# Segment sums of payload rows: five chunks are placed in PSUM by registers and added at once

## What was changed

The ring has four lots (two in the old ring, two more in memory that is free at this time), so the one-hots are built two batches ahead. PSUM has four places of two banks each, one for half a batch. Five neighbouring chunks touch at most five neighbouring blocks; VectorE computes once, for each chunk, the column at which its block lies in the place. TensorE loads these columns into registers, twenty for two batches, and accumulates each product there onto zeros; ScalarE writes the zeros. VectorE adds all five blocks of a place to `att` in one instruction of 5 x 129 columns. The filler product is gone, and the comparison reads its row of numbers from SBUF instead of PSUM.

```diff
--- before.py
+++ after.py
@@ -56,7 +56,13 @@
 AGW = D + ATTN + 1
 SW = D + 1
 EPS = 1e-5
-BANKS = 5
+HALFB = BT // 2
+LOTS = 4
+AHEAD = LOTS // 2
+WSTEP = 171
+WSPAN = 1024
+WFREE = 4 * HALFB
+FIRSTS = -(-CHUNKS // 8) * 8
 GD = 4
 GLO = P // GD
 GRP = NB * GLO
@@ -152,6 +158,8 @@
         q_f = arena[:, A_Q:A_Q + NB * ATTN]
         qst = q_f.rearrange("p (b a) -> p b a", a=ATTN)
         onehot = oh_f[:, 0:RING * P].rearrange("p (k s) -> p k s", k=RING)
+        more_oh = arena[:, A_HT:A_HT + RING * P].rearrange("p (k s) -> p k s", k=RING)
+        more_pay = arena[:, A_HT + RING * P:A_HT + RING * (P + PAY)].rearrange("p (k w) -> p k w", w=PAY)
         identb = sb("identb", [P, P], BF16)
         meta_s = sb("meta_s", [P, CHUNKS + 2 * BT, 2])
         idx_d = sb("idx_d", [P, EC])
@@ -167,7 +175,10 @@
         padidx = sb("padidx", [P, NB], I32)
         zt, pr = zpr[:, 0], zpr[:, 1]
 
-        pos = sb("pos", [P, EC])[:, :]
+        pos_w = sb("pos", [P, FIRSTS + 2 * BATCHES])
+        pos = pos_w[:, 0:EC]
+        places = pos_w[0:1, 0:CHUNKS].bitcast(I32)
+        firsts = pos_w[0:1, FIRSTS:FIRSTS + 2 * BATCHES].bitcast(I32)
         sc = sb("sc", [P, BT])
         wexp = sb("wexp", [P, BT])
         mrun = sb("mrun", [P, 1])
@@ -245,6 +256,20 @@
         def g3(v):
             return v.rearrange("p (b d) -> p b d", b=GB)
 
+        def lot_hot(h):
+            lot = slice(h % 2 * BT, h % 2 * BT + BT)
+            return (onehot, more_oh)[h // 2][:, lot, :]
+
+        def lot_pay(h):
+            lot = slice(h % 2 * BT, h % 2 * BT + BT)
+            return (ring[:, :, D:ROW], more_pay)[h // 2][:, lot, :]
+
+        def pay_in(h, use):
+            return use * 16 + 16 + (16 * (SCAT_TURNS + 1) if h < 2 else 0)
+
+        def place(j):
+            return ps[:, j * WSPAN:j * WSPAN + HALFB * WSTEP].rearrange("p (s w) -> p s w", w=WSTEP)[:, :, 0:SW]
+
         xn1 = big[:, 0:NP].rearrange("p (b d) -> p b d", d=D)
         aggT = big[:, NP:2 * NP]
         acc_a = big[:, 0:NB * AGW].rearrange("p (b d) -> p b d", d=AGW)
@@ -354,10 +379,10 @@
                  "bn_ac bn_bias bn_w l1_mm l1_relu n3_o n3_T n3_hs n3_st "
                  "n4_in n4_m n4_T n4_Tc n4_mm n4_h n4_st n4_meanc "
                  "n5_sT n5_sTc n5_m n5_msg n5_T n5_Tc n5_rz n5_rza n5_nn n5_npre n5_n n5_hn n5_hnT n5_out n5_st "
-                 "s_var s_std s_root s_rooted s_idx s_hold s_ps s_free").split()
+                 "s_var s_std s_root s_rooted s_idx s_hold s_ps s_free w_clear").split()
         S = {n: sem(n) for n in names}
-        s_pay = [sem(f"s_pay{i}") for i in range(2)]
-        s_oh = [sem(f"s_oh{i}") for i in range(2)]
+        s_pay = [sem(f"s_pay{i}") for i in range(LOTS)]
+        s_oh = sem("s_oh")
 
         s_row = [sem(f"s_row{i}") for i in range(ADEEP * BT)]
         s_win = sem("s_win")
@@ -423,7 +448,7 @@
             return 16 * uses
 
 
-        PS0 = [0, CHUNKS]
+        PS0 = [(LOTS - 2) * BT, CHUNKS + (LOTS - 2) * BT]
 
         def free(eng, n, bt, deep=2):
 
@@ -487,11 +512,13 @@
             for k in range(ADEEP * BT):
                 sp.wait_ge(s_row[k], row_base(k, 0))
             pl = payload.rearrange("(c p) w -> p c w", p=P)
-            with sp.Fori(0, TURNS) as turn:
-                for h in range(2):
-                    free(sp, 0, turn * 2 + h)
-                    sp.dma_start(ring[:, h * BT:(h + 1) * BT, D:ROW],
-                                 pl[:, bass.ds(turn * RING + h * BT, BT), :]).then_inc(s_pay[h], 16)
+            with sp.Fori(0, BATCHES // LOTS) as turn:
+                for h in range(LOTS):
+                    bt = turn * LOTS + h
+                    free(sp, 0, bt, LOTS)
+                    if h == 2:
+                        sp.wait_ge(S["added"], 1)
+                    sp.dma_start(lot_pay(h), pl[:, bass.ds(bt * BT, BT), :]).then_inc(s_pay[h], 16)
 
             kt = ky_table.rearrange("(b p) d -> p b d", p=P)
             with sp.Fori(0, NG) as t:
@@ -858,6 +885,21 @@
 
             regs = [dve.alloc_register(f"dve_blk{k}") for k in range(BT)]
 
+            def chunk_places():
+
+                dve.wait_ge(S["s_idx"], 2 * SCAT_TURNS + 2)
+                rows_ = blk_s[0:1, :].rearrange("p (b s) -> p b s", s=BSTRIDE)
+                first2 = firsts.rearrange("p (b q) -> p b q", q=2)
+                for q in range(2):
+                    chain(v.tensor_scalar(first2[:, :, q], rows_[:, :, q * HALFB], float(NB - HALFB), None, ALU.min))
+                to = places.rearrange("p (b q k) -> p b q k", q=2, k=HALFB)
+                for q in range(2):
+                    chain(v.tensor_tensor(to[:, :, q, :], rows_[:, :, q * HALFB:(q + 1) * HALFB],
+                                          first2[:, :, q].unsqueeze(2).to_broadcast([1, BATCHES, HALFB]), ALU.subtract))
+                to = places.rearrange("p (t j k) -> p t j k", j=4, k=HALFB)
+                for j in range(4):
+                    chain(v.tensor_scalar(to[:, :, j, :], to[:, :, j, :], float(WSTEP), float(j * WSPAN), ALU.mult, ALU.add))
+
             def blocks(table, bt, count=BT):
 
                 dve.load(regs[:count], table[0:1, bass.ds(bt * BSTRIDE, count)])
@@ -987,45 +1029,48 @@
                 split(xn1[:, t * GB:(t + 1) * GB, :], hsp[:, t * GB:(t + 1) * GB, :, :], g3(aggT[:, 0:GW]))\
                     .then_inc(S["hsp"], 1)
                 dve.wait_ge(S["hsp"], t + 1)
+            chunk_places()
             by_src()
             dve.wait_ge(S["t_mm"], 2 * NB)
             chain(v.memset(att[:, :], 0.0))
             chain(v.tensor_scalar(col[:, 1:2], r_("eps"), 1.0, None, ALU.add))
-            dve.sem_inc(S["s_free"], BANKS)
+            dve.sem_inc(S["s_free"], WFREE)
 
 
             def p_hot(bt, h, use):
 
-                dve.wait_ge(s_pay[h], use * 16 + 16 + 16 * (SCAT_TURNS + 1))
-                lot = slice(h * BT, (h + 1) * BT)
-                chain(v.tensor_copy(meta_s[:, bass.ds(bt * BT, BT), :], ring[:, lot, 2 * D + 1:ROW]))
-                v.tensor_tensor(onehot[:, lot, :], over(iota_ps[:, 0:P], BT),
-                                along(meta_s[:, bass.ds(bt * BT, BT), 0], P), ALU.is_equal).then_inc(s_oh[h], 1)
-
-            def p_sums(bt, h, bs, chunks_):
-                for k in chunks_:
-                    bank = (1 + (h * BT + k) % BANKS) * 512
-                    dve.wait_ge(S["s_ps"], product(0, bt, k))
-                    dve.wait_ge(S["s_free"], bt * BT + (BANKS + k))
-                    a = att3[:, bass.ds(bs[k], 1), :].rearrange("p a d -> p (a d)")
-                    v.tensor_tensor(a, a, ps[:, bank:bank + SW], ALU.add).then_inc(S["s_free"], 1)
-
-
-            p_hot(0, 0, 0)
-            with dve.Fori(0, TURNS - 1) as turn:
-                chain.loop(turn, 2)
-                for h in range(2):
-                    bt = turn * 2 + h
-                    bs = blocks(blk_s, bt)
-                    p_sums(bt, h, bs, range(0, BT // 2))
-                    p_hot(bt + 1, 1 - h, turn + h)
-                    p_sums(bt, h, bs, range(BT // 2, BT))
-            chain.end(TURNS - 1)
-            p_hot(BATCHES - 1, 1, TURNS - 1)
-            for h in range(2):
-                bt = BATCHES - 2 + h
-                p_sums(bt, h, blocks(blk_s, bt), range(0, BT))
-            dve.wait_ge(S["s_free"], BANKS + CHUNKS)
+                dve.wait_ge(s_pay[h], pay_in(h, use))
+                chain(v.tensor_copy(meta_s[:, bass.ds(bt * BT, BT), :], lot_pay(h)[:, :, D + 1:PAY]))
+                v.tensor_tensor(lot_hot(h), over(c_("iota", 0, P), BT),
+                                along(meta_s[:, bass.ds(bt * BT, BT), 0], P), ALU.is_equal).then_inc(s_oh, 1)
+
+            def p_sum(bt, h, q, first):
+
+                j = (h * 2 + q) % 4
+                dve.wait_ge(S["s_ps"], product(0, bt, q * HALFB + HALFB - 1))
+                dve.wait_ge(S["s_free"], bt * BT + (q * HALFB + WFREE))
+                a = att3[:, bass.ds(first, HALFB), :]
+                v.tensor_tensor(a, a, place(j), ALU.add).then_inc(S["s_free"], HALFB)
+
+            def p_turn(turn, last):
+
+                dve.load(regs[:2 * LOTS], firsts[:, bass.ds(turn * 2 * LOTS, 2 * LOTS)])
+                bs = [dve.snap(r, min_val=0, max_val=NB - HALFB) for r in regs[:2 * LOTS]]
+                for h in range(LOTS):
+                    bt, then = turn * LOTS + h, h + AHEAD
+                    p_sum(bt, h, 0, bs[2 * h])
+                    if not (last and then >= LOTS):
+                        p_hot(bt + AHEAD, then % LOTS, turn + then // LOTS)
+                    p_sum(bt, h, 1, bs[2 * h + 1])
+
+            for h in range(AHEAD):
+                p_hot(h, h, 0)
+            with dve.Fori(0, BATCHES // LOTS - 1) as turn:
+                chain.loop(turn, LOTS)
+                p_turn(turn, False)
+            chain.end(BATCHES // LOTS - 1)
+            p_turn(BATCHES // LOTS - 1, True)
+            dve.wait_ge(S["s_free"], WFREE + CHUNKS)
 
 
             chain(v.tensor_copy(deg[:, :], att3[:, :, D]))
```

(35 more changed lines are left out.)

## The program it belongs to

```python
n = x.shape[0]
src = edge_index[0]
sums = jax.ops.segment_sum(edge_attr, src, num_segments=n)
cnt = jax.ops.segment_sum(jnp.ones((edge_attr.shape[0],), edge_attr.dtype), src, num_segments=n)
```

## The kernel as it stood

| | us |
|---|---|
| median of 3 runs | 5186.5 |
| the profiled execution's own time | 5195.33 |
| its span in the profile | 5193.4 |
| busy in the span: TensorE | 3357.9 (65%) |
| busy in the span: VectorE | 2899.6 (56%) |
| busy in the span: ScalarE | 1120.5 (22%) |
| busy in the span: GpSimd | 1783.6 (34%) |
| mean granted TensorE clock | 0.829 of full speed |

### One profiled run, no edit

The page is one execution under the profiler, slowest core; times in us unless marked ns, Lnnn a source line. Parts: engine busy times, 40 slices in busy tenths (PEclk is TensorE's granted clock), DMA queues, the critical chain, the costliest instruction groups (busy, mean ns, idle before and its releaser), DMA issues.

```text
span 5193.4 us, 70078 instructions
## 1 busy us (share of the span) xinstructions
PE 3357.9 (65%) x18583; PEld 2280.0 (44%) x18623; DVE 2899.6 (56%) x6801; ACT 1120.5 (22%) x2397; POOL 1783.6 (34%) x1964
## 2 busy tenths in 40 slices
PE   0030555567986666656777777775552999559985
PEld 0020333333444444445666666664331555435553
DVE  8998999940006666655666666665557000440026
ACT  0001555510000000023444444443221000200013
POOL 3777777776000000006777777770000000000000
PEclk9999755589998999876777777776665999779998
DMA  4332677799973333202222222232000666046620
GB/s 109 98 109 73 229 249 251 244 248 245 201 162 93 93 93 93 73 32 67 75 74 74 74 74 74 75 72 20 11 7 25 215 199 192 0 150 202 199 84 22
DMA packets 674619, 607.50 MB, mean 117 GB/s; under 512 B 347482, under 2 KB 611839, under 8 KB 668040
## 3 DMA queue, kind: packets, MB, share of 16 engines
q1 hardware_dynamic: 284804, 303.11, 20.2%
q10 hardware_dynamic: 317828, 158.22, 11.6%
q0 software_dynamic: 71936, 145.53, 10.4%
HBM read 370.25 MB, written 159.44 MB: 102 GB/s over the span
## 4 chain that ended last, share of the span: by engine, by line
PE 43%; DVE 30%; issue 14%; DVEq 6%; DMA 4%; ACT 2%; POOL 0%; ACTq 0%; SPq 0%; POOLq 0%
PE ps L1710 15%; PE ps L1853 7%; PE ps L1744 6%; PE ps L1787 5%; DVE arena L851 3%; DVE big L851 3%; DMA att<-atab 3%; DVE arena L1070 3%; DVEq L863 3%; PE ps L1617 2%; PE ps L1609 2%; DVE arena L773 2%; PE ps L1832 2%; PE ps L1602 1%; DVE att L1011 1%
## 5 line engine op out<-in xcount | busy, mean ns | idle before, releaser
L552 POOL DMA_INDIRECT arena<-ky_table,idx x590 | 575.3, 975 | 1283.6 <-issue 1239.4
L605 POOL DMA_INDIRECT payload<-arena,sidx x830 | 809.6, 975 | 259.2 <-issue 188.1
L1787 PE MATMUL ps<-arena 128*128 128x129 f32 x1760 | 420.0, 341 | 211.1 <-DVE att L1011 197.9
L1710 PE MATMUL ps<-arena 128*128 128x385 bf16 (+1 forms) x2450 | 422.6, 328 | 56.4 <-DVE st L1269 32.4
L1744 PE MATMUL ps<-att,arena 128*128 128x512 bf16 (+1 forms) x1872 | 405.8, 375 | 65.0 <-DMA att<-atab 61.5
L1787 PEld LDWEIGHTS ps<-arena 128*128 128x128 f32 x1760 | 296.7, 211 | 338.3 <-DVE att L1011 253.3
L1710 PE MATMUL ps<-arena,big 128*128 128x385 bf16 (+1 forms) x2352 | 402.7, 326 | 0.0
L1011 DVE TENSOR_TENSOR att<-att,ps 128x129 f32 x880 | 254.4, 289 | 247.3 <-issue 78.8
L1112 DVE TENSOR_TENSOR big<-big,ps 128x193 f32 x792 | 282.1, 356 | 192.1 <-PE ps L1853 98.2
L1602 PE MATMUL ps<-cst,arena 128*128 128x128 f32 (+1 forms) x588 | 131.9, 385 | 367.4 <-DVE arena L773 118.7
L1853 PE MATMUL ps<-arena 128*128 128x193 f32 x1180 | 365.6, 460 | 1.8 <-DVE big L1112 1.6
(11 more groups left out here) (309 smaller groups left out, 5091.4 us busy)
## 6 DMA issues: line engine op xcount, KB each, us to landing
arena<-atab SPq DMA_DIRECT2D x98, 800.0 KB
atab<-att ACTq DMA_DIRECT2D x49, 1568.0 KB, 5.9
big<-atab SPq DMA_DIRECT2D x98, 768.0 KB
arena<-payload SPq DMA_DIRECT2D x88, 655.0 KB
arena<-in_edge_attr SPq DMA_DIRECT2D x83, 640.0 KB
payload<-arena,sidx POOLq DMA_INDIRECT x831, 5.1
arena<-ky_table,idx POOLq DMA_INDIRECT x590, 2.6
ky_table<-arena SPq DMA_DIRECT2D x7, 672.0 KB, 3.5
```

What stands on the lines that cost most here:

```text
L552: pool.indirect_dma_start(out=to, out_offset=None, in_=table, in_offset=bass.IndirectOffsetOnAxis(ap=idx[:, k:k + 1], axis=0)).then_inc(s_ ...
L605: pool.indirect_dma_start(out=payload, out_offset=bass.IndirectOffsetOnAxis(ap=sidx[:, h * BT + k:h * BT + k + 1], axis=0), in_=ring[:, h ...
L1710: ins = m.matmul(ps[:, i * 512:i * 512 + w], pieces[i][q][:, h, :], hspw[:, k, 0:w], start=k == 0, stop=k == NB - 1)
L1787: m.matmul(ps[:, bank:bank + SW], onehot[:, slot, :], ring[:, slot, D:D + SW], start=True, stop=True).then_inc(S["s_ps"], 1)
```

## Measured

The edit saved 6.9% of the run time.

The kernel took 4832.99 us (median of 4 runs, 4826.27 to 4841.19) against 5188.89 us of the kernel before (4 runs, 5184.45 to 5194.69). The ratio is 0.9314, with a 95% interval of 0.9296 to 0.9332: 356 us less.

The account below looks back on a forecast made before the run. The prediction took VectorE to set the payload stage's 7.3 us a batch (642 us for 88 batches). It expected 4.7 us a batch, 414 us for the stage, 228 us less: 4958 us, 8 times in 10 between 4885 and 5065.

Parts of the forecast that it names:

- First mis-sized term: Payload stage, VectorE after the change: 4.1 us a batch, from two additions 1.9, comparison 1.7 and register load 0.5 us.
- Second mis-sized term: Payload stage, TensorE after the change: products 3.3 to 4.0 us a batch, plus 1 us of register-load issue if not hidden.
- the 4.7 us: Payload stage: forecast time of a batch, with TensorE and VectorE ending close together; 414 us for the stage.
- the reading of 0.44 us: Payload stage, TensorE: products with the filler start 0.44 us apart; without it 0.33 to 0.40 us was taken.
- The feared side: Payload stage: products not issued ahead, clock lower, 0.65 us each, 8.4 us a batch, 5285 us in all; slower 0.04.

## Looking back

### Why the prediction was wrong in size and right in direction

- **What bounded the stage.** The prediction held that VectorE set the 7.3 us of a batch: two groups of five additions of 2.02 us each, a comparison of 1.7 us with its copy, and a gap of about 1.6 us for a load of ten registers. That was right, though only 1.06 us of the gap is the load; the rest is register and loop work of VectorE's sequencer, the part that fetches and issues its instructions. Taking TensorE's filler product out of the kernel before changed nothing (5186.7 against 5182.2 us, ratio 1.0007), though the granted clock fell from 0.90 to 0.50, that is to 1.2 GHz, and made TensorE slower: 0.43 us a product instead of 0.335 us with the filler.
- **The main cause of the gain.** VectorE's time per batch fell from 7.3 to 3.32 us; over 88 batches the stage fell from 642 to 293 us, 349 of the 356 us. 2.3 of the 4.0 us are the additions: ten that wait for each other, 2.02 us for five, became two of 0.82 us. The other 1.7 us are the gap at the end of a batch, which is gone. With the additions put back one by one with their waits the kernel took 251 us more (5084.2 against 4833.0 us); about 27 us of that is the register load, which these waits expose again.
- **The part of the additions, taken apart.** The prediction gave the gain to one instruction in place of five. In the main it is the wait that went. Single additions that wait for each other start 0.444 us apart, and without these waits 0.20 us; the kernel then took 4879.6 us instead of 5084.2 us. So 204 us are the waits, and 47 us, down to 4833.0 us, the instruction count. The waits were needed before, when two neighbouring chunks could belong to one block; since PSUM sums the chunks of a block first, the five additions touch five different blocks (leaving the waits out of the kernel before was not tried, for that reason). The Trainium skill, "VectorE: DVE Perf Modes", section "The DRAIN you can't avoid", says that a semaphore after each of eight copies costs nothing extra. Here both variants raise a semaphore after each addition; what costs is the wait for it, 0.444 against 0.20 us.
- **First mis-sized term: VectorE's batch, 4.1 us forecast, 3.32 us measured.** 0.5 us of it was the register load, which was taken as exposed once in four batches. It is not: the load (0.60 + 0.22 us) runs while the comparison of 1.49 us keeps VectorE busy. Before, it came behind additions that each waited for the one before, and VectorE's sequencer reached it only when the last of them had started. Moving the load of ten registers behind the comparison in the kernel before gained 93 us (5089.5 against 5182.2 us), which is 88 times the load's 1.06 us. The rest, 0.3 us, is that the forecast added durations and gaps (1.9 us for two additions that took 1.7 us, 1.7 us for a copy and comparison that took 1.6 us): an operation starts about 0.08 us before the record of the one before it ends. The Trainium skill, "Perfetto Trace Analysis", section "Per-instruction lifecycle: what the profiler-reported window actually captures", describes a wait queue that lets the sequencer decode on while a VectorE instruction waits; the trace differs. Each comparison waits for its copy's semaphore, and at all 78 comparisons between 1560 and 1820 us of the kernel after the sequencer begins its next work only 0.01 us behind the comparison's start, after 0.6 to 0.7 us without any. So one open wait holds it. What it does run past is an addition whose waits are met and which only stands behind the busy comparison, and so the load is hidden. With the five blocks added one by one, the same load of eight registers left VectorE idle for 1.42 us where the additions wait for each other, and for nothing where they don't.
- **Second mis-sized term, the one that set the 4.7 us: TensorE.** The forecast was 3.3 to 4.0 us a batch for ten products and 1 us for the register load; the ten products took 2.3 to 2.4 us. The step that failed is the reading of 0.44 us as the time of a product with its filler. It is the pace at which VectorE's additions free the banks ((2.02 - 0.29) / 4 = 0.43 us; the prediction had put them 0.403 us apart). Where no bank was waited for, product and filler started 0.335 us apart in the same trace, so the filler's share was 0.11 us; without it products now start 0.23 us apart. A register for each product's place added nothing that shows in this pace. The load of twenty registers does show, as a pause of 1.5 to 2 us every two batches. At its shortest, 4.7 + 1.5 us for two batches, TensorE's round is 3.1 us a batch (an estimate from the products' 4.74 us and this pause). So the two engines do end close together, as forecast, but at 3.1 and 3.3 us instead of 4.7 us, and VectorE, which has no gap left, is the limit. 4.7 - 3.32 = 1.38 us, times 88, is 121 of the 125 us that the forecast missed.
- **The parts that looked like helpers.** With two lots of payload in place of four the kernel took 4992.4 us, 159 us more: a load of 4.3 to 4.6 us, the comparison and the products then follow each other, and the granted clock is 0.84. The part that the clock has in the 159 us was not separated. With a filler product of 160 columns put back the kernel after took 4858.7 us, 26 us more. Taking the filler out of the kernel before gave nothing by itself (four lots alone were not tried there). After the change four lots and the missing filler are both needed, to keep the next limit below VectorE's 3.32 us.
- **The feared side.** The way to slower was a fall of the clock without the filler, with products that can't be issued ahead, 5285 us. Neither came: the granted clock in the stage is 0.91 to 0.95 after the change, with TensorE 80% busy.
- **What stays open.** The stage explains 349 us; the other 7 us are not traced to anything. The two profiled executions are 369 us apart, with 7 us of it before the stage and 13 us behind it, and in the variants these two parts vary by about as much.

### What to carry to other kernels

Look at what a chain of short VectorE instructions waits for: if each waits for its predecessor, the wait can cost more than the work, and summing first in PSUM, where TensorE has time for it, makes the additions independent. Place register loads where the sequencer reaches them while a long operation runs, with no open semaphore wait between the two. When one limit falls by half, size the next ones (the ring's round trip, the other engine's loop) from rows in which they wait for nothing: the 0.44 us between products here was the pace of the engine that they waited for. And where a view names an engine for a wait, look whether it had long been done; twice here the idle time of VectorE was the work of its own sequencer.

### What the runs showed of the hardware that was not expected

- Two VectorE additions of 129 fp32 elements without a wait between them start 0.20 us apart, though each record lasts 0.28 us; with a wait for the predecessor's semaphore they start 0.43 to 0.44 us apart.
- A load of registers from SBUF took 1.06 us for ten and 0.60 us for eight on VectorE's sequencer, and 1.36 us for twenty on TensorE's. Behind five additions that wait for each other the load of eight left VectorE idle for 1.42 us, behind five that don't for nothing.
- VectorE's sequencer did not run past one open semaphore wait: it began its next work 0.01 us behind the start of each comparison that waited for its copy. It did run past an addition whose waits were met, 0.7 to 1.1 us before that addition started.
- Without its filler the kernel before was granted a clock of 0.50 through nearly the whole stage, with TensorE 69% busy by its records; with the filler it was granted 0.90 at 69% busy, and with the filler and the register load moved 1.00 at 75% busy.
- A product of 129 fp32 columns with its weight load starts 0.23 us behind the one before at a granted clock of 0.91 to 0.95, and 0.43 us at 0.50; a filler of 160 or of 256 bf16 columns beside it makes it 0.335 us.
- One load of 655 KB in rows of 524 bytes takes 4.3 to 4.6 us; with several in flight the stage moved 200 GB/s.
